# Sorting the later batch tiles' embeddings by d on GpSimd instead of ScalarE

**Profiler page.** One profiled execution on the slowest core, in us unless ns is written; L12 is line 12 of the kernel. 1 busy time (PEld: TensorE's weight loads), 2 busy tenths in 40 slices (PEclk: granted clock), 3 DMA queues, 4 the chain that ended last, 5 costly groups with the idle time before them and its releaser, 6 DMA issues.

```text
span 906.1 us, 14449 instructions
## 1 busy us (share of the span) xinstructions
PE 843.3 (93%) x3605; PEld 672.6 (74%) x3605; DVE 761.7 (84%) x2392; ACT 766.0 (85%) x2582; POOL 664.0 (73%) x631
## 2 busy tenths in 40 slices
PE   0347999999999999999999999999999999999997
PEld 0134788888887788888888788888888888888763
DVE  0015899999999999999999999998899999999773
ACT  0416999999989899999999999999999999999862
POOL 6752788887778888888788888866776766667680
PEclk9968999999999999999999999999999999999999
DMA  9107676667765767666776776677766767665420
GB/s 270 19 9 187 170 162 159 155 159 160 180 150 143 162 150 166 155 158 155 175 163 157 158 162 145 159 163 159 159 156 160 165 151 156 158 144 106 94 48 0
DMA packets 56720, 131.51 MB, mean 145 GB/s; under 512 B 8683, under 2 KB 22027, under 8 KB 56540
## 3 DMA queue, kind: packets, MB, share of 16 engines
q0 software_dynamic: 22384, 68.70, 41.9%
q1 hardware_dynamic: 31324, 58.14, 19.6%
q10 hardware_dynamic: 2928, 3.76, 1.3%
HBM read 60.94 MB, written 5.15 MB: 73 GB/s over the span
## 4 chain that ended last, share of the span: by engine, by line
PE 86%; ACT 4%; POOL 3%; DVE 3%; issue 2%; another core or an unknown queue 2%; DMA 1%; DVEq 0%
PE ya L769 15%; PE ya L771 14%; PE ya L770 14%; PE yd L769 11%; PE yd L771 11%; PE yd L770 11%; POOL emb L321 3%; PE acc L769 3%; PE acc L770 3%; PE acc L771 3%; ACT scaled L499 3%; DVE acc L674 1%; PE yd L903 1%; PE acc L798 1%
## 5 line engine op out<-in xcount | busy, mean ns | idle before, releaser
L499 ACT ACTIVATE scaled<-ya,emb 128x128 f32<-128x128 f32 x2312 | 662.6, 384 | 56.5 <-PE ya L771 48.5
L674 DVE SCALAR_TENSOR_TENSOR acc<-yd,emb,acc 128x128 f32<-128x128 f32 x1400 | 394.4, 341 | 5.5 <-PE yd L771 5.5
L345 POOL TENSOR_TENSOR quarter<-scaled 128x512 f32<-128x512 f32 x127 | 196.0, 1543 | 66.1 <-DMA scaled<-scaled 48.6
L769 PE MATMUL ya<-w_hi,prev_hi 128*128 128x512 f32 x578 | 229.3, 397 | 7.3 <-ACT scaled L499 3.7
L770 PE MATMUL ya<-w_lo,prev_hi 128*128 128x512 f32 x578 | 226.2, 391 | 0.0
L771 PE MATMUL ya<-w_hi,prev_lo 128*128 128x512 f32 x578 | 226.1, 391 | 0.0
L338 POOL DMA_DIRECT2D scaled<-scaled x127 | 120.0, 945 | 105.8 <-ACT scaled L499 99.5
L769 PE MATMUL yd<-w_hi,prev_hi 128*128 128x512 f32 x446 | 174.8, 392 | 0.6 <-DVE pooled_b L699 0.6
L771 PE MATMUL yd<-w_hi,prev_lo 128*128 128x512 f32 x446 | 173.6, 389 | 0.0
L770 PE MATMUL yd<-w_lo,prev_hi 128*128 128x512 f32 x446 | 173.6, 389 | 0.0
L321 POOL DMA_INDIRECT emb<-in_tbl,idx x128 | 132.8, 1038 | 31.6 <-issue 21.0
(11 more groups left out here) (103 smaller groups left out, 732.3 us busy)
## 6 DMA issues: line engine op xcount, KB each, us to landing
scaled<-scaled POOLq DMA_DIRECT2D x127, 512.0 KB
xb<-xt_scratch SPq DMA_DIRECT2D x62, 512.0 KB
x<-xt_scratch SPq DMA_DIRECT2D x62, 192.0 KB
xm<-xt_scratch SPq DMA_DIRECT2D x30, 256.0 KB
scaled<-in_L_rec_filter SPq DMA_DIRECT2D x8, 256.0 KB
emb<-in_tbl,idx POOLq DMA_INDIRECT x128
xt_scratch<-xt_stage SPq DMA_DIRECT2D x7, 256.0 KB
w_second_index_twice<-in_L_rec_filter ACTq DMA_DIRECT2D x2, 512.0 KB
```

Of the source, the lines that this page charges most:

```text
L345: pool.tensor_tensor(four, piece[:, 0:C], piece[:, C:2 * C], ALU.add).then_inc(quartered, 1)
L499: op = act.activation(scaled[:, tile % PR, C * j + N * i:C * j + N * (i + 1)], ya[:, n % RA, N * i:N * (i + 1)], ACT.Copy, scale=scale_of( ...
L674: dve.scalar_tensor_tensor(after, y_part, scale_of(tile, HB * j + i), before, ALU.mult, ALU.add).then_inc(chained, 1)
L769: pe.matmul(dst, v_hi, m_hi, start=start, stop=False)
```

**Old kernel.**

| | before |
|---|---|
| median of 3 runs | 904.39 us (903.89 to 904.73) |
| profiled execution | 907.9 us |
| its span | 906.1 us |
| TensorE matmuls busy | 843.3 us (93%) |
| VectorE busy | 761.7 us (84%) |
| ScalarE busy | 766.0 us (85%) |
| GpSimd busy | 664.0 us (73%) |
| transposes of the six turns (L778) begin at | 213.56, 239.3, 415.94, 441.7, 616.41, 642.2 us |
| chain of waits that ended last | TensorE 86%, ScalarE 4%, GpSimd 3%, VectorE 3% |

**Computes.**

```python
e = jnp.stack([tbl_0[ids[:, 0]], ..., tbl_31[ids[:, 31]]], axis=1)   # (512, 32, 32)
x0 = prev = e
for W in (filter_0, filter_1):            # to 128 fields each
    z = jnp.einsum('bhd,bmd->bhmd', x0, prev).reshape(b, h * m, d)
    prev = jax.nn.relu(jnp.einsum('bpd,pn->bnd', z, W[0]))
    outs.append(prev)
z = jnp.sum(jnp.concatenate(outs, axis=1), axis=-1)
h = jnp.concatenate([z, dense_ctx], axis=1)
h = jnp.maximum(h @ W_top1 + b_top1, 0.0)
h = jnp.maximum(h @ W_top2 + b_top2, 0.0)
y = h @ W_top3
```

**Patch.** The two copies of each turning chunk that ScalarE made after its third bank (j = 2) of the tiles q = 0 and q = 1 are made by GpSimd, as tensor_copy of the same 128x256 pieces, after halve, sum_up and the gathers of the same tiles. GpSimd waits for the gathers ahead of a batch tile's first piece, and for the turn of the batch tile before. The copies of batch tile 0 stay on ScalarE.

```diff
@@ -382,6 +382,15 @@
                     pool.wait_ge(small_lo_ready, c - 1)
                 pool.tensor_tensor(small[:], x16[:, 0, :], x16[:, 1, :], ALU.mult).then_inc(small_ready, 1)
 
+            def sort_d(bt, half_of, piece):
+                if (half_of, piece) == (0, 0):
+                    pool.wait_ge(gathered[bt], 16 * F)
+                pool.wait_ge(a_used, turn_number(bt - 1, half_of) + 1)
+                first = 4 * half_of + 2 * piece
+                groups = slice(first, first + 2)
+                pool.tensor_copy(emb_sorted[:, groups, :].rearrange("b g (h d) -> b g h d", d=DC),
+                                 emb[:, bt, :].rearrange("b (h g d) -> b g h d", g=CPB, d=DC)[:, groups]).then_inc(sorted_d, 1)
+
             def small_low(c):
                 pool.wait_ge(small_hi_ready, c)
                 low_third = small_split[0:F]
@@ -403,6 +412,8 @@
                     if c < GATHER_CHUNKS:
                         for bt, f in later[per_tile[DC * c + q]:per_tile[DC * c + q + 1]]:
                             gather(bt, f, gathered[bt])
+                    if turning(c) and q < SORT_PARTS:
+                        sort_d(*turning(c), q)
                     if GATHER_CHUNKS <= c < CHUNKS - 2 and q == 1:
                         small_product(c + 2)
                     if q == 1 and c % CPB == CPB - 1:
@@ -452,9 +463,9 @@
             for q in range(H1 // P):
                 copy_ctx_share(q)
 
-            def sort_d(bt, fields, groups=slice(0, CPB)):
-                act.activation(emb_sorted[:, groups, DC * fields.start:DC * fields.stop].rearrange("b g (h d) -> b g h d", d=DC),
-                               emb[:, bt, D * fields.start:D * fields.stop].rearrange("b (h g d) -> b g h d", g=CPB, d=DC)[:, groups],
+            def sort_first(fields):
+                act.activation(emb_sorted[:, :, DC * fields.start:DC * fields.stop].rearrange("b g (h d) -> b g h d", d=DC),
+                               emb[:, 0, D * fields.start:D * fields.stop].rearrange("b (h g d) -> b g h d", g=CPB, d=DC),
                                ACT.Copy).then_inc(sorted_d, 1)
 
             def stage_xt(bt, half_of):
@@ -517,10 +528,10 @@
                 spread_up(i, slice(4 * i, EARLY), 0)
                 spread_up(i, slice(0, 4 * i + 4), F - 4 * i)
             repeat_four_times(slice(0, EARLY))
-            sort_d(0, slice(0, EARLY))
+            sort_first(slice(0, EARLY))
             act.wait_ge(gathered[0], 16 * (F - EARLY))
             repeat_four_times(slice(EARLY, F))
-            sort_d(0, slice(EARLY, F))
+            sort_first(slice(EARLY, F))
             act.wait_ge(first_turned, 1)
             act.activation(first_x, xm_ps[:], ACT.Copy).then_inc(first_x_copied, 1)
             act.wait_ge(first_turned, 3)
@@ -535,12 +546,6 @@
                         if turning(c) and (q, j) == TURN_AT:
                             stage_xt(*turning(c))
                         scale_bank(c, q, j)
-                        if turning(c) and j == 2 and q < SORT_PARTS:
-                            bt, half_of = turning(c)
-                            if half_of == 0 and q == 0:
-                                act.wait_ge(gathered[bt], 16 * F)
-                            first = 4 * half_of + 2 * q
-                            sort_d(bt, slice(0, F), slice(first, first + 2))
                         if c == 0:
                             if (q, j) == (1, 0):
                                 split_high(1, 0)
```

**Effect.** Change in run time: +3.1%.

| | before | after |
|---|---|---|
| median of 8 runs each | 904.77 us (903.24 to 905.91) | 932.98 us (930.88 to 935.33) |
| ratio, 95% interval | | 1.0313 [1.0299, 1.0328] |
| span of the profiled execution | 906.1 us | 934.1 us |
| TensorE matmuls busy | 843.3 us | 850.7 us |
| GpSimd busy | 664.0 us | 667.2 us |

The account below looks back on a forecast made before the run. The prediction took TensorE to bound the kernel and added the second copies' lateness, less ScalarE's earlier hand-over: 904.4 + 25.6 - 1.6 = 928.4 us, between 918 and 937.

Parts of the forecast that it names:

- TensorE's waits go straight into the time, ScalarE's saving is worth nothing: Around the first turn TensorE is busy 26.72 of 27 us; its waits add time, ScalarE's some 5 us saved almost nothing.
- The possible gain of 1.7 us from the 0.28 us gaps at the turns: At each of six turns TensorE misses 0.28 us; relieving ScalarE could gain at most that, 1.7 us in all.
- The first copy adds nothing, as the DMA's landing isn't tied to it: GpSimd's first copy in a turning chunk was to add no time, since the accumulating DMA lands independently of it.
- The second copy is late by 4.3, 4.8, 6.1, 4.8, 3.0 and 2.6 us, 25.6 in all: At six turns GpSimd's second copy, behind sum_up and any gathers, delays TensorE's transposes, 25.6 us in all; copy priced 0.74 us.
- 1 to 2 us off (1.6 in the sum), since ScalarE hands its banks over a little earlier: ScalarE, relieved of a copy, may hand its banks over earlier; 1 to 2 us taken off, 1.6 in the sum.
- A sum with no term for the clock: The forecast 904.4 + 25.6 - 1.6 = 928.4 us, counting late copies and ScalarE's relief, with no clock term behind waits.
- The way to the other side, 903 us, if the DMA landed earlier: With ScalarE and GpSimd less pressed, DMA lands earlier, copies come in time, 0.28 us gaps close: 903 us; faster 0.03.

**Why the change costs 28 us, and what of the prediction held.**

The change moves the twelve sorting copies of the batch tiles 1 to 3 from ScalarE to GpSimd. The time went from 904.77 to 932.98 us, ratio 1.0313 [1.0299, 1.0328]. The main cause is the order on GpSimd: the second copy of each turning chunk stands behind the sum of the tile before, which waits for an accumulating DMA that lands 8.3 to 8.8 us after its issue, and behind the gathers. TensorE, which bounds the kernel, waited 22.8 us for it over the six turns. With the copies put straight ahead of that sum, in the same tiles of the same engine, the kernel took 905.27 us against 905.76 before (ratio 0.9998 [0.9987, 1.001]). With the copies behind that sum but ahead of the gathers it still took 924.99 us, with 17.0 us of waits: most of the lateness is the sum with its DMA. The rest of the loss, 6 to 9 us, is TensorE's clock, which fell to half behind each wait.

- **TensorE's waits go straight into the time, ScalarE's saving is worth nothing.** Held. With both copies of a chunk made on GpSimd early enough the kernel took 904.86 us, ratio 1.0004 [0.9992, 1.0017], though ScalarE had 5 us less to do. The possible gain of 1.7 us from the 0.28 us gaps at the turns didn't come: at a turn TensorE waits for ScalarE to empty a ya buffer, and ScalarE's copies stood in the two tiles ahead. TensorE's waits of this kind were 3.7 us in all before and 3.5 in that kernel.
- **The first copy adds nothing, as the DMA's landing isn't tied to it.** Held within 0.3 us. The next sum still began with the landing of the DMA, at 213.27 against 213.50 before, while TensorE's passes ahead of the turn ran 0.55 us earlier than before.
- **The second copy is late by 4.3, 4.8, 6.1, 4.8, 3.0 and 2.6 us, 25.6 in all.** The mechanism held, and the sizes within 0.9 us each; measured were waits of 4.29, 3.92, 5.57, 4.32, 2.15 and 2.52, in all 22.8. Of the difference, 1.9 us are the price of the copy: an addition of the same shape takes 0.74 us, the copy took 0.43, six times 0.3 less. The other 0.9 is a matter of counting. The profile counts a wait from the modelled end of the last pass, 0.39 us after its start, but passes start 0.227 us apart. Counted from where the next pass would have started (213.01 at the first turn, for transposes at 217.46), the six come to 23.7 us. The Trainium skill, GPSIMD Engine Reference, section "4.1 Engine selection", has one-input operations at about line rate and two-input ones about 2x slower on GpSimd than on VectorE. On two inputs the trace agrees: additions of 128x512 took GpSimd 1.26 us (L345 at the turns) and subtractions of 128x512 took VectorE 0.68 (L613). GpSimd's one-input copy of 128x256 took 0.43 us, and no run here has VectorE make it.
- **1 to 2 us off (1.6 in the sum), since ScalarE hands its banks over a little earlier.** Not seen. At the first turn the halving was issued at 204.46 instead of 205.00, 0.54 us earlier, but TensorE's passes were 0.55 us earlier too. What does come off is another thing, the six gaps of 0.28 us that the waits replace, 1.7 us. That the two numbers are alike is luck.
- **A sum with no term for the clock.** This is the step that failed: what was summed was the lateness of the copies, and nothing for what TensorE does behind a wait. 928.4 us was the forecast, and the waits alone would have given 904.8 + 22.8 - 1.7 = 925.9, which is 7.1 us under the 933.0 measured. Behind each wait TensorE ran at the granted clock 0.50 for 3 to 4.6 us, which cost about 1.5 us a turn, 9.1 us in the profiled execution. With the waits filled by 97 useless passes (22.0 us, so nearly as long) and the copies as late as ever, the clock stayed at 1.00 through all six turns and the kernel took 927.1 us, 5.9 less than the changed one. The forecast ended only 4.6 us short because two errors ran against each other: it had 24.0 us where waits less gaps gave 21.1, and nothing where the low clock gave 7.1. The stated range, 918 to 937, held the time because it was wide, not because anything in it stood for the clock. The Trainium skill, TensorE: Matmul & The Clock Gate, section "HAM oscillation — how this bites in real kernels", describes this pattern: waits between bursts of matmuls bring the clock down again, and each burst then starts slow. The trace of the changed kernel agrees at all six waits. In the kernel with the copies ahead of the gathers, with waits of 2.1 to 3.65 us, four were followed by half clock and cost 1.5 us each beyond the wait; two (2.68 and 2.56 us) were followed by full clock and cost nothing beyond it.
- **The way to the other side, 903 us, if the DMA landed earlier.** It didn't: at the first turn it was 8.8 us from the DMA's issue to the next sum, and 8.5 in the kernel before.

Extra load on GpSimd and contention with VectorE are no part of it: the same twelve copies made on GpSimd in addition, into a buffer that nobody reads, left the kernel at 904.92 us, ratio 0.9995 [0.9981, 1.001].

What stays open: the low clock cost 9.1 us in the profiled execution, but only 7.1 by the medians and 5.9 by the kernel with the filled waits. That profiled execution took 935.88 us, 2.9 above its kernel's median, and isn't typical in its time; why isn't known. The fall itself isn't peculiar to it: the mean granted clock was 0.974 to 0.980 in all ten executions of the changed kernel and 0.989 to 0.994 in the four with filled waits. A low stretch near the end of the kernel, which comes in some executions and not in others, stands in the trace with filled waits and not in that of the changed kernel; how much of the difference it makes up isn't shown. Open is also what decides whether the clock falls behind a wait of 2 to 3 us.

**What to carry to other kernels.**

Before moving work to a less busy engine, find its place in that engine's program order and ask what the instruction ahead of it waits for: 0.43 us of copy cost 4.7 us a turn because it stood behind a wait for a DMA (and the gathers), and nothing when it stood ahead. On an engine that sums up what DMAs bring, put what the bounding engine needs ahead of the waits. And price a new wait of a bounding TensorE at more than its length: here 22.8 us of waits cost 28.2.

**What was not expected of the hardware.**

- A single wait of TensorE of 2.15 us, after long work at full clock, was enough for 3.2 us at half clock behind it. Yet in the kernel with the copies ahead of the gathers a wait of 2.68 us was followed by full clock, and one of 2.11 us by half clock: the fall doesn't follow from the length of the wait alone.
- GpSimd copied 128x256 float32 words with runs of four in 0.43 us, as fast as ScalarE did (0.43 to 0.44). In the kernel with the copies ahead of the sum, at the first turn, the profile shows the copy overlapping with the issue of GpSimd's own accumulating DMA (209.82 to 210.64 and 209.22 to 210.23); there it took 0.82 us.
